# Graph layers: three products a tile, and a fourth for one tile of each pair

## The edit

Each tile gets products with three quads, and each pair of tiles has one further product: for the fourth quad of the second tile where that tile reaches a fourth quad, of the first otherwise. A second word a batch (`fourths`) holds for both pairs the place of that quad in the ring (7 bits) and which tile it is (1 bit). TensorE and VectorE both read it into a register; TensorE uses it for the address in the ring and for the address in PSUM. Only the first product of a pair has `start` set. VectorE's fourth operation a batch, over 512 edges, becomes two over 128 edges. A pair in which both tiles reach a fourth quad counts as a violation.

```diff
 # TensorE
                 def load_word(batch):
                     words[batch] = pe.value_load(v.words[:, batch:batch + 1], min_val=0, max_val=2 ** 31 - 1)
+                    fourths[batch] = pe.value_load(v.fourths[:, batch:batch + 1], min_val=0, max_val=2 ** 31 - 1)
...
                     for n in range(2):
                         q = pair % 2 * 2 + n
                         slot = nc.s_assert_within((words[batch] >> (8 * q)) & 127, 0, RING_QUADS - 1)
-                        for j in range(WINDOW):
-                            last = pe.matmul(bank_now[:, n * D:n * D + D], spread[batch % SPREADS][:, j, q * P:q * P + P],
-                                             ring[:, bass.ds(slot + j, 1), :].rearrange("p a b -> p (a b)"), start=(j == 0), stop=(j == WINDOW - 1))
-                    last.then_inc(expanded, 1)
+                        for j in range(WINDOW - 1):
+                            pe.matmul(bank_now[:, n * D:n * D + D], spread[batch % SPREADS][:, j, q * P:q * P + P],
+                                      ring[:, bass.ds(slot + j, 1), :].rearrange("p a b -> p (a b)"), start=(n == 0 and j == 0), stop=False)
+                    of_pair = fourths[batch] >> (16 * (pair % 2))
+                    slot = nc.s_assert_within(of_pair & 127, 0, RING_QUADS + WRAP - 1)
+                    tile = nc.s_assert_within((of_pair >> 8) & 1, 0, 1)
+                    pe.matmul(bank_now[:, bass.ds(tile * D, D)], spread[batch % SPREADS][:, WINDOW - 1, pair % 2 * P:pair % 2 * P + P],
+                              ring[:, bass.ds(slot, 1), :].rearrange("p a b -> p (a b)"), start=False, stop=True).then_inc(expanded, 1)
...
 # VectorE, build
-                    for j in range(WINDOW):
-                        last = dve.scalar_tensor_tensor(spread[batch % SPREADS][:, j, :], p_node[h % 2][:], v.quarter_node[:, j:j + 1],
-                                                        features[h].rearrange("p a b -> p (a b)"), ALU.is_equal, ALU.mult)
+                    flat = features[h].rearrange("p a b -> p (a b)")
+                    word = dve.value_load(v.fourths[:, batch:batch + 1], min_val=0, max_val=2 ** 31 - 1)
+                    for j in range(WINDOW - 1):
+                        dve.scalar_tensor_tensor(spread[batch % SPREADS][:, j, :], p_node[h % 2][:], v.quarter_node[:, j:j + 1], flat, ALU.is_equal, ALU.mult)
+                    for m in range(2):
+                        tile = nc.s_assert_within((word >> (16 * m + 8)) & 1, 0, 1)
+                        edges = bass.ds(tile * P + 2 * P * m, P)
+                        last = dve.scalar_tensor_tensor(spread[batch % SPREADS][:, WINDOW - 1, m * P:m * P + P], p_node[h % 2][:, edges],
+                                                        v.quarter_node[:, WINDOW - 1:WINDOW], flat[:, edges], ALU.is_equal, ALU.mult)
                     last.then_inc(built, 1)
...
 # GpSimd, once, and the waits that follow it (VectorE, too, then waits for words_in at 32 before the batches)
+                pool.dma_start(v.batch_fourth[:, 0:BATCHES].rearrange("a (c j) -> (a c) j", j=CHUNK // BATCH), fourth[:]).then_inc(tables_out, 16)
+                pool.dma_start(v.batch_fourth[:, BATCHES:], zero_word[:]).then_inc(tables_out, 16)
...
-                pool.wait_ge(tables_out, 48)
+                pool.wait_ge(tables_out, 80)
                 pool.dma_start(v.words[:], v.batch_word).then_inc(words_in, 16)
+                pool.dma_start(v.fourths[:], v.batch_fourth).then_inc(words_in, 16)
...
 # VectorE, once: the words (eleven more small operations, each waited for; four of them shown)
+                    tables.link(dve.tensor_tensor(over, most, base, ALU.subtract))
+                    tables.link(dve.tensor_scalar(long[:], over, float(4 * WINDOW - 5), None, ALU.is_gt))
...
+                    tables.link(dve.tensor_scalar(fourth_int[:, 0, :], second, 256.0, float(WINDOW - 1), ALU.mult, ALU.add))
...
+                    dve.tensor_tensor(fourth[:], fourth_int[:, 0, 0:CHUNK // BATCH], of_two[:, 0, :], ALU.bitwise_or).then_inc(tables_ready, 1)
```

More of the change, by code:

```diff
@@ L152, in build_program @@
         v.batch_word = nc.dram_tensor("batch_word", (1, BATCHES + 1), I32).ap()
+        v.batch_fourth = nc.dram_tensor("batch_fourth", (1, BATCHES + 1), I32).ap()
         v.near_rows = nc.dram_tensor("near_rows", (1, TILES * P), BF16).ap()
@@ L183, in build_program @@
         v.words = sb("words", [1, BATCHES + 1], I32)
+        v.fourths = sb("fourths", [1, BATCHES + 1], I32)
         v.scattered_order = sb("scattered_order", [1, 1], I32)
@@ L258, in front_phase @@
         word = sb("word", [CHUNKS, CHUNK // BATCH], I32)
+        fourth = sb("fourth", [CHUNKS, CHUNK // BATCH], I32)
+        long = sb("long", [CHUNKS, CHUNK])
+        fourth_at = sb("fourth_at", [CHUNKS, 4, CHUNK // 2])
+        fourth_int = sb("fourth_int", [CHUNKS, 2, CHUNK // 2], I32)
         shifted = sb("shifted", [CHUNKS, BATCH - 1, CHUNK // BATCH], I32)
@@ L410, in _ @@
                 load_x(2)
-                sp.wait_ge(tables_out, 48)
+                sp.wait_ge(tables_out, 80)
                 for batch in range(4):
@@ L460, in _ @@
             def _(pe):
-                words = {}
+                words, fourths = {}, {}
                 def load_word(batch):
                     words[batch] = pe.value_load(v.words[:, batch:batch + 1], min_val=0, max_val=2 ** 31 - 1)
+                    fourths[batch] = pe.value_load(v.fourths[:, batch:batch + 1], min_val=0, max_val=2 ** 31 - 1)
                 def unit(b, j):
@@ L506, in expand @@
                     if pair == 0:
-                        pe.wait_ge(words_in, 16)
+                        pe.wait_ge(words_in, 32)
                         load_word(0)
@@ L640, in positions @@
                     tables.link(dve.tensor_tensor(shifted[:, 1, :], shifted[:, 1, :], shifted[:, 2, :], ALU.bitwise_or))
-                    dve.tensor_tensor(word[:], shifted[:, 0, :], shifted[:, 1, :], ALU.bitwise_or).then_inc(tables_ready, 1)
+                    tables.link(dve.tensor_tensor(word[:], shifted[:, 0, :], shifted[:, 1, :], ALU.bitwise_or))
+                    of_pair = ints[:, 2, :].rearrange("c (h q) -> c q h", q=2)
+                    tables.link(dve.tensor_tensor(over, most, base, ALU.subtract))
+                    tables.link(dve.tensor_scalar(long[:], over, float(4 * WINDOW - 5), None, ALU.is_gt))
+                    second = long[:].rearrange("c (h q) -> c q h", q=2)[:, 1, :]
+                    tables.link(dve.tensor_copy(fourth_at[:, 0, :], of_pair[:, 0, :]))
+                    tables.link(dve.tensor_tensor(fourth_at[:, 1, :], of_pair[:, 1, :], fourth_at[:, 0, :], ALU.subtract))
+                    tables.link(dve.tensor_tensor(fourth_at[:, 1, :], fourth_at[:, 1, :], second, ALU.mult))
+                    tables.link(dve.tensor_tensor(fourth_at[:, 0, :], fourth_at[:, 0, :], fourth_at[:, 1, :], ALU.add))
+                    tables.link(dve.tensor_scalar(fourth_int[:, 0, :], second, 256.0, float(WINDOW - 1), ALU.mult, ALU.add))
+                    tables.link(dve.tensor_tensor(fourth_int[:, 1, :], fourth_at[:, 0, :], fourth_int[:, 0, :], ALU.add))
+                    of_two = fourth_int[:, 1, :].rearrange("c (h q) -> c q h", q=2)
+                    tables.link(dve.tensor_scalar(fourth_int[:, 0, 0:CHUNK // BATCH], of_two[:, 1, :], 16, None, ALU.logical_shift_left))
+                    dve.tensor_tensor(fourth[:], fourth_int[:, 0, 0:CHUNK // BATCH], of_two[:, 0, :], ALU.bitwise_or).then_inc(tables_ready, 1)
                 def nears():
@@ L670, in misfits @@
                     tables.link(dve.tensor_tensor(small[:, 7, :], small[:, 5, :], small[:, 6, :], ALU.add))
+                    of_pair = long[:].rearrange("c (h q) -> c q h", q=2)
+                    tables.link(dve.tensor_tensor(fourth_at[:, 2, :], of_pair[:, 0, :], of_pair[:, 1, :], ALU.mult))
+                    tables.link(dve.tensor_reduce(fourth_at[:, 3, 0:1], fourth_at[:, 2, :], AX.X, ALU.add))
                     tables.link(dve.tensor_reduce(chunk[:, 0:1], small[:, 7, :], AX.X, ALU.add))
+                    tables.link(dve.tensor_tensor(chunk[:, 0:1], chunk[:, 0:1], fourth_at[:, 3, 0:1], ALU.add))
                 def block_starts():
@@ L784, in _ @@
                 tables.settle()
-                dve.wait_ge(tables_out, 48)
+                dve.wait_ge(tables_out, 80)
+                dve.wait_ge(words_in, 32)
                 unrolled(dve, BATCHES, 4, (0, build), (0, between))
```

## What the kernel has to compute

```python
row, col = src, dst                    # edge_index = stack([src, dst])
def fctp_messages(x, e, W1, W2, W3, W4):
    xs, xv = x[:, :64], x[:, 64:].reshape(-1, 32, 3)
    es, ev = e[:, :8],  e[:, 8:].reshape(-1, 8, 3)
    s1 = einsum('ea,eb,abc->ec', xs, es, W1);   s2 = einsum('eai,ebi,abc->ec', xv, ev, W2)
    v1 = einsum('ea,ebi,abc->eci', xs, ev, W3); v2 = einsum('eai,eb,abc->eci', xv, es, W4)
    return concat([s1 + s2, v1 + v2])  # constant factors left out
messages = fctp_messages(x[col], edge_attr_32, W1, W2, W3, W4) @ Wm + bm
agg = segment_sum(messages, row, N_NODES)
x = layernorm(x + x + concat([x, agg]) @ Wu + bu)
```

## The kernel as it stood

| what | before |
|---|---|
| median of 3 runs | 2896.62 us (2895.91 to 2900.24) |
| the profiled execution | 2895.57 us, span 2893.8 us |
| TensorE matmul / weight load busy | 2619.8 us (91%) / 2333.3 us (81%) |
| VectorE / ScalarE / GpSimd busy | 1998.9 us (69%) / 707.5 us (24%) / 1664.0 us (58%) |
| the message products, records | 6272 x 304 ns |
| memory read and written | 377.76 MB and 228.11 MB, 209 GB/s over the span |

### One profiled run, no edit

How to read it: one execution, slowest core, us unless ns; L and a number is a source line. 1 busy time by engine, 2 the same in 40 slices (tenths; PEclk the granted TensorE clock), 3 DMA queues, 4 the chain that set the end, 5 groups by cost and what they waited for, 6 DMA issues and landing times. The chain is left out here.

```text
span 2893.8 us, 57553 instructions
## 1 busy us (share of the span) xinstructions
PE 2619.8 (91%) x16776; PEld 2333.3 (81%) x16776; DVE 1998.9 (69%) x5311; ACT 707.5 (24%) x2075; POOL 1664.0 (58%) x1771
## 2 busy tenths in 40 slices
PE   3599999999999999996999986999899999999997
PEld 1488788888888888886999985988888888888887
DVE  7367676666677767763788875767766676667676
ACT  1133233333333333321111111222222222222221
POOL 1266566656666666664000016777777777777775
PEclk7799999999999999998999997999999999999999
DMA  7999999999999999994787855333333333333332
GB/s 292 282 316 313 283 307 316 316 308 313 310 310 313 309 317 316 315 291 172 241 276 269 276 196 144 89 88 86 100 88 86 89 99 88 86 88 99 88 87 68
DMA packets 452373, 609.93 MB, mean 211 GB/s; under 512 B 81687, under 2 KB 378345, under 8 KB 439482
## 3 DMA queue, kind: packets, MB, share of 16 engines
q10 hardware_dynamic: 237795, 282.85, 30.3%
q1 hardware_dynamic: 130104, 174.19, 19.3%
q0 software_dynamic: 84176, 149.08, 17.9%
HBM read 377.76 MB, written 228.11 MB: 209 GB/s over the span
## 5 line engine op out<-in xcount | busy, mean ns | idle before, releaser
L442 POOL DMA_INDIRECT placed<-message,slots_now x784 | 763.5, 974 | 531.9 <-ACT message L601 376.4
L1396 POOL DMA_INDIRECT f_y<-y_table,b_rec x894 | 855.8, 957 | 290.5 <-issue 177.9
L524 PEld LDWEIGHTS g_bank<-quad_ring,front_work 128*128 128x128 f32 x6272 | 878.7, 191 | 142.4 <-issue 139.8
L524 PE MATMUL g_bank<-quad_ring,front_work 128*128 x6272 | 942.7, 304 | 50.0 <-DMA quad_ring<-products 49.2
L760 DVE SCALAR_TENSOR_TENSOR front_work<-g_bank,quarter_node,front_work 128x512 f32<-128x512 f32 x784 | 529.8, 743 | 88.1 <-PE g_bank L501 87.1
L1586 PE MATMUL e_bank<-f_msg,f_hot 128*126 128x160 f32 x1788 | 387.9, 312 | 72.5 <-DVE f_msg L1460 71.4
L1581 PE MATMUL e_bank<-f_msg,f_hot 128*126 128x160 f32 x1788 | 396.0, 303 | 18.4 <-DVE f_msg L1460 15.0
L1457 DVE TENSOR_TENSOR f_msg<-e_bank,f_y 128x256 f32<-128x256 f32 x447 | 189.2, 423 | 320.0 <-issue 219.8
L1586 PEld LDWEIGHTS e_bank<-f_msg,f_hot 128*126 128x126 f32 x1788 | 282.2, 190 | 124.0 <-DVE f_msg L1460 122.9
L1569 PE MATMUL e_bank<-fc,b_hidden 100*128 100x192 f32 x1788 | 372.4, 331 | 0.0
L601 ACT COPY message<-g_bank 128x320 f32<-128x320 f32 x392 | 167.4, 427 | 632.1 <-PE g_bank L524 627.6
(11 more groups left out here) (238 smaller groups left out, 2498.8 us busy)
## 6 DMA issues: line engine op xcount, KB each, us to landing
products<-g ACTq DMA_DIRECT2D x49, 2560.0 KB
quad_ring<-products ACTq DMA_DIRECT2D x98, 1280.0 KB
big<-placed SPq DMA_DIRECT2D x49, 1458.0 KB, 7.1
front_work<-in_e_t SPq DMA_DIRECT2D x784, 64.0 KB
b_lengths<-length_parts ACTq DMA_DIRECT2D x447, 45.0 KB
f_y<-y_table,b_rec POOLq DMA_INDIRECT x894
placed<-message,slots_now POOLq DMA_INDIRECT x784
placed<-zeros SPq DMA_DIRECT2D x1, 8100.0 KB, 31.6
```

What stands on the lines that cost most here:

```text
L442: pool.indirect_dma_start(v.placed[:, :], bass.IndirectOffsetOnAxis(slots_now[tile // SET % SLOT_SETS][:, tile % SET:tile % SET + 1], 0), ...
L524: last = pe.matmul(bank_now[:, n * D:n * D + D], spread[batch % SPREADS][:, j, q * P:q * P + P], ring[:, bass.ds(slot + j, 1), :].rearrang ...
L1396: pool.indirect_dma_start(f_y[:, tile % Y_RING, :], None, v.y_table[:, :], bass.IndirectOffsetOnAxis(b_rec[b % REC_RING][:, j, 0:1], 0)).t ...
```

## Measured

The kernel now needs 2.8% more time.

The kernel became slower: 2977.68 us (2970.72 to 2982.85, 8 runs) against 2896.27 us before (8 runs), a ratio of 1.0283 (95% interval 1.0267 to 1.0298). The profiled execution has a span of 2986.0 us. The front stage grew: from the first to the last message product it took 1433.0 - 104.4 = 1328.6 us, before 1335.4 - 106.6 = 1228.8; what follows it took 1553.1 us, before 1558.4. In what follows, the array is the part of TensorE that does the products, and its sequencer is the part that works through its instruction stream: register arithmetic, reads of words, waits and the issue of products.

What follows compares the result with a forecast made beforehand. TensorE paces the front stage: 118 us saved less allowances leaves about 95 us, but nearly full DMA engines turn most into waiting, leaving about 30 us gained. Predicted 2,866 us, range 2,812 to 2,892.

Steps and rivals of the forecast that it cites:

- the allowance of 10 to 25 us: Front stage, TensorE: charge for a second word read per batch and a placed product's address arithmetic, 10 to 25 us.
- The 118 us of array time to be saved: Front stage, TensorE: one product of about 0.30 us removed in each of 392 pairs, 118 us, all on the path.
- a wait for the ring of products: Front stage: TensorE, waiting 46.4 us for the ring before, would turn most of its 95 us gain into this wait.
- The 317 GB/s that were taken for a full server: Front stage, DMA engines: bytes per busy share looked like a full server near 317 GB/s, leaving little idle time.
- The way to the other side: Front stage: placed product's register work stalls TensorE 0.35 us in every pair, time near 2,915 us; slower by over 0.2%: 0.11.
- VectorE's slack: Front stage: VectorE, busy for 140.01 of 200 us, has room for two quarter-width operations and a word read per batch.
- The 3 us for the longer start: Start of the kernel: 3 us charged for the longer table chain and two small transfers.

## Afterwards

### Why the prediction was wrong

The forecast was 2,866 us, faster than before; the kernel took 2977.68 us, against 2896.27 before. The main cause: the change shortened the work of TensorE's array, which does the products, by 0.28 us a pair, and lengthened by more the instruction stream that TensorE's sequencer works through (register arithmetic, reads of words, waits, the issue of products), until the stream was the longer one. The sequencer's pauses of over 0.25 us, in which it stopped for others, fell from 6.17 us to 0.46 us in a turn of eight pairs of tiles. The register work of a batch's two pairs grew from 1.85 + 1.78 to 2.04 + 2.32 us, and a second read of a word came on top, 0.30 us at best and 0.89 us before the pair behind the count of places. The sequencer had been up to three microseconds ahead of the array, and long reads were hidden in that lead; after the change the lead was used up, and the array stood idle for 0.79 us before one pair and 1.87 us before another of every eight (medians). A turn grew from 25.05 to 26.92 us. Taking away the second read (with its part of the arithmetic) gave 2872.11 us and taking away only the arithmetic and the placed address 2872.72, against 2977.68 with both, where the kernel before took 2896 to 2904.

Point by point:

- The step that failed was the allowance of 10 to 25 us for the second word read and the address arithmetic, with the reason that the read in place hid behind the node products, 1.02 us of array work. It did not hide behind them; it hid in the sequencer's lead, which the same change consumed. Put alone into the kernel with eight products a pair, a second read cost 49.9 us; with the shorter array and the arithmetic, taking away either of the two gave back some 105 us (2977.68 against 2872.11 and 2872.72). These costs do not add: with both gone the kernel took 2890.95 us, no better than with one (the front stage alone took 1216.1 us, with one of them gone 1205.9 and 1206.8). A sum of allowances could not have held them. Nothing in the busy rows showed the stream's length; the starts of the read and of the pair behind it did.
- The 118 us of array time to be saved were right in size: an undisturbed pair was 0.28 us shorter, 392 x 0.28 = 110 us.
- The DMA engines were expected to be the limit, and most of the gain to turn into a wait for the ring of products. In the changed kernel they were not: their share was 0.88 to 0.90 from 200 to 1200 us, before 0.97 to 0.99, and the wait for the ring was 38.7 us, before 46.4. As the next limit they fit the runs, though that their rate sets the wait is not shown by itself. With either the second read or the arithmetic gone the share was again 0.97 to 0.99 from 400 to 1200 us. With the second read gone TensorE waited for the ring 69.2 us in 31 waits, with read and arithmetic both gone 76.1 us in 30, and neither came near 2,790 to 2,810 us, the estimate for a kernel that only the array holds up, with a turn of 22.9 us; the 2872.11 us of the first lie near the 2,866 that was forecast. With the arithmetic alone gone a rest of the reads' delay stayed (0.73 us before one pair of eight), so that run's 2872.72 us are not the transfers' alone. The 317 GB/s that were taken for a full server were not a ceiling: with the second read gone one stretch of 200 us reached 327.
- The way to the other side was named, register work that stalls TensorE for 0.35 us in every pair, at 2,915 us. Its kind was right, its place and size were not: 2.7 us in all, before two of eight pairs, and it had been given a chance of 0.11.
- VectorE's slack was judged rightly: without VectorE's read the kernel took 2979.06 us, ratio 1.0263 (1.0246 to 1.028) against 1.0283 (1.0267 to 1.0298).
- The 3 us for the longer start did not show: the first product stood at 104.4 us, before at 106.6.

Three explanations fell. VectorE's read was named by the waits for 54.7 us, but taking it out changed nothing and the idle time only changed its name. The row length of the products' write was not what slows a read: with rows of 2,560 bytes in place of 20,480 the longest read of the second word was 1462 ns and the time 2995.85 us. And the lower granted clock is too small a part: between 150 and 1250 us the changed kernel was at 1.2 GHz for 64.8 us and the one without VectorE's read for 13.7, and these two profiled executions took 2987.8 and 2978.63 us, 9 us apart where the change cost 81. Still open is why a read slows while products are being written; moving that write, or the reads, to another part of a turn was not tried.

### What to carry to other kernels

TensorE has two lengths to watch: the work of its array and that of its instruction stream. Before trading products for register arithmetic or words read at run time, take two things from the trace: the sequencer's lead (the start of a read against the start of the product behind it) and the stream's work of a whole turn, with the reads at their slow duration. Compare that work with what the array has left after the saving. When two small costs each seem hidden, ask whether they hide in the same slack.

### What the runs showed of the hardware

- A read of one 4-byte word from SBUF into a register took 303 ns (median of 316 reads, none over 670) in quiet parts of a turn and 922 ns (median of 143, up to 1574) while the 2,560 KB of a block's products were being written, on TensorE and on VectorE alike (VectorE's before the second batch of a turn: 0.94 us). The page "DMA: Bandwidth & Descriptors" of the Trainium skill, section on latency and other measured facts, states a floor of about 600 ns for a `tensor_load`, the name under which these reads show; the rows here go down to 294 ns, so the measurement decides.
- TensorE's sequencer ran up to three microseconds ahead of the array (reads started 2.26 to 3.11 us before the first product behind them, medians by place, in the kernel before). The page "TensorE: Matmul & The Clock Gate" of the Trainium skill gives the engine a queue of 64 entries in its table of specifications; the lead agrees with a deep queue, but no run here counts its entries.
- A pair's register work took 1.55 to 2.32 us of sequencer time (medians) beside 2.0 us (seven products) and 2.3 us (eight) of array time. The instructions that form one further ring address and one PSUM address, with one more read, were enough to change which of the two is longer.
